# Spreading the bias rows of a decoder layer with four products on 32 array rows each

## The chip, the cores and the metric

The kernel runs on all 8 NeuronCores of one Trainium2 chip. Each core works on two of the sixteen sequences; nothing is exchanged between cores. The metric is the device time in microseconds (us) of the slowest core.

## The reference, cut to what matters

One decoder layer on 16 sequences of 112 tokens, width 256, three sublayers one after the other, each followed by a layer norm:

```
x = ln(x + linear_attention_block(x))        # b_out, gamma, beta, b1, b2; 16 heads, 64 features, elu(.)+1
x = ln(x + differential_cross_attention(x, ctx))   # ctx is 16 x 375 x 256; bp, lq1, lk1, lq2, lk2, subln_w
x = ln(x + causal_attention_and_moe(x))      # ln1_w, ln2_w; 8 experts, top 2
```

Twelve small vectors are used along the width of the rows of tokens: `b_out`, `gamma`, `beta`, `b2`, `bp`, `ln1_w`, `ln2_w` (256 each), `subln_w` (16) and `lq1`, `lk1`, `lq2`, `lk2` (8 each), 1840 numbers in all. Since tokens lie on the partitions, each vector has to stand on all 112 partitions before an engine can add or multiply by it.

## The kernel before, in words

The two sequences of a core are called A and B. Every engine has a list written out by hand (`TENSOR_ORDER`, `VECTOR_ORDER`, `SCALAR_ORDER`, `GPSIMD_ORDER`) that names stages in the order in which that engine issues them; the generators of the engine's block yield a stage's name and then its waits and instructions, and the function `together` interleaves them by the list. An engine works strictly through its own list; between engines there are only semaphores.

The 1840 numbers arrive as one array `rows`. GpSimd first clears the tile `ROWL` (112 partitions x 460, a part of `ACC`, L525). ScalarE's queue then issues one DMA (L640) that lays the array into the tile as four rows of 460. TensorE spreads them: the product k has as its stationary operand the column k of the identity matrix, repeated to 112 columns, and as its moving operand `ROWL`, so that each of its 112 output rows is row k. The four products go to four PSUM banks (`RB`, L385): `PM[:,1]`, `PM[:,2]`, `PS[:,2]`, `PS[:,3]`. They stand at two places of TensorE's list, products 0 and 1 in the stage `rows0` between `A.k` and `A.q`, products 2 and 3 in `rows1` between `A.kf0` and `A.ctxT0`. ScalarE copies the first two from PSUM into `ROW` (`rows0_sb`, L653, ahead of `A.k_sb` on its list), VectorE the last two (`rows1_sb`, L825, behind `A.kf_sb`). A product is float32, and each product shows in the profile as two TensorE instructions with two weight loads; all products made by the helper `product` carry its line, L1185.

Around them lie these stages of sequence A: `A.k`, `A.q`, `A.v` are the projections (weights by DMAs, `q_loaded`, `v_loaded`; the value weights are issued at L466); `A.kf0` makes the key features from `k_sb` with four products on 64 array rows each, in pairs on the two halves of the partitions; ScalarE (L693, L696) and VectorE (L900, `A.kf_sb`) turn them into elu(.)+1. Behind `A.kf_sb` VectorE has `rows1_sb`, the constants `sel` (L832 to L835, twelve casts and two reductions), `A.qf_sb` (L904) and `A.kv_sb` (L910). On TensorE follow `A.ctxT0`, `A.ctxT1` (transposes of the context, L1234, L1235; they wait for the context, for `v_sb` and for `rows_a`), `A.qf0`, `A.kv0`, `A.kv1` (waits for `A.kf_sb`), `A.xk0`, `A.xk1` (keys of the context), `B.xT` (waits for `rows_d`), and `A.at0`, which waits for `A.kv_sb` and `A.qf_sb`.

Where a product has fewer than 128 array rows or output columns, the rows or columns that it occupies follow from the partitions of its operands. The causal attention's value stage (L1528, `cpv`) is such a place: four products of 448 columns, each with 32 output columns of the array, behind each other.

Of the kernel before, what the change touches and what calls it, by code (L numbers as in the profile page):

```python
# [20 lines left out]
NB, S, D = BATCH // CORES, 112, 256  # L21
# [15 lines left out]
Q = 32  # L37
# [96 lines left out]


TENSOR_ORDER = """
A.xT A.k rows0 A.q A.v A.kf0 rows1 A.ctxT0 A.ctxT1 A.qf0 A.kv0 A.kv1 A.xk0 A.xk1 B.xT A.at0 A.at1 B.k B.q A.atT B.v A.wo B.kf0
A.xv0 B.qf0 A.x1T A.xv1 A.h0 A.h1 A.h2 A.h3 A.w2_0 A.w2_1 A.w2_2 A.w2_3 B.kv0 B.kv1 A.xv2 B.at0 B.at1 B.ctxT0 A.x2T B.ctxT1 B.atT
A.xq0 A.xq1 B.wo B.xk0 A.stack0 B.xk1 B.x1T A.first0.0 A.first0.1 B.h0 A.first0.2 B.h1 B.xv0 A.first0.3 A.first0.4 B.h2 A.first0.5
A.stack1 A.first0.6 A.first0.7 B.h3 A.first0.8 B.xv1 A.first0.9 A.first0.10 A.turn0.0 B.xv2 A.first0.11 B.w2_0 B.w2_1 A.first0.12  # L140
# [79 lines left out]
def decoder_layer(nc, io, out):  # L220
    with ExitStack() as ctx:
        def sb(name, shape, dt=F32):
            return ctx.enter_context(nc.sbuf_tensor(name, shape, dt))
# [4 lines left out]
        def sm(name):  # L228
            return ctx.enter_context(nc.semaphore(name))
# [39 lines left out]
        ROWL = ACC.rearrange("p u d -> p (u d)")[:, 0:N_ROW // 4]  # L269
# [13 lines left out]
        ident = sb("ident", [P, P])  # L283
# [101 lines left out]
        RB = [PM[:, 1], PM[:, 2], PS[:, 2], PS[:, 3]]  # L385
# [41 lines left out]
        late_loaded, rows_loaded, pd_loaded = sm("late_loaded"), sm("rows_loaded"), sm("pd_loaded")  # L427
        rows_ps, rows_a, rows_d = sm("rows_ps"), sm("rows_a"), sm("rows_d")
# [208 lines left out]
        @block.scalar  # L637
        def _(act):
            act.wait_ge(pool_set, 1)
            act.dma_start(ROWL[0:4, :], io["rows"].rearrange("(k n) -> k n", k=4)).then_inc(rows_loaded, 16)  # L640

            def constants():
                yield "pd_sb"
# [168 lines left out]
        def _(dve):  # L812

            def constants():
                yield "init"
                dve.wait_ge(consts_set, 1)
                dve.tensor_reduce(FOLD[:], ident[:].rearrange("p (a r) -> p r a", r=Q), AX, ALU.add).then_inc(sel_set, 1)
                dve.tensor_reduce(BLOCK[:], ident[:].rearrange("p (b d) -> p b d", d=HD), AX, ALU.add).then_inc(sel_set, 1)
                dve.wait_ge(sel_set, 2)
                dve.tensor_reduce(PLACE[:], BLOCK[:].rearrange("p (a i) -> p i a", i=4), AX, ALU.add).then_inc(sel_set, 1)  # L820
                yield "rows1_sb"
                dve.wait_ge(rows_ps, 2)
                n = N_ROW // 4
                for k in range(2, 4):
                    ins = dve.tensor_copy(ROW[:, k * n:(k + 1) * n], RB[k][0:S, 0:n])  # L825
                ins.then_inc(rows_d, 1)
                yield "sel"
                dve.wait_ge(pool_set, POOL_SET)
                for g, rows in enumerate(rows_of):
                    for view, slots in ((SQ_HI, (1, 2)), (SQ_LO, (3,))):  # L830
                        for slot in slots:
                            dve.tensor_copy(view[rows, g, rows_of[slot]], FOLD[rows, :]).then_inc(sel_set, 1)  # L832
                dve.tensor_reduce(HEADS[:], FOLD[:].rearrange("p (j d) -> p j d", j=G), AX, ALU.add).then_inc(sel_set, 1)
                dve.wait_ge(sel_set, SEL_SET - 1)
                dve.tensor_reduce(HEADS[maxrows, :], FOLD[maxrows, 0:MAXROWS].rearrange("p (t j) -> p j t", t=2), AX, ALU.add  # L835
                                  ).then_inc(sel_set, 1)
                yield "lam0"
                dve.wait_ge(rows_a, 1)
                dve.wait_ge(rows_d, 1)
                dve.tensor_tensor(LPR[:], LQK[:, 0::2, :], LQK[:, 1::2, :], ALU.mult).then_inc(lam_step, 1)  # L840
                dve.wait_ge(lam_step, 1)
                dve.tensor_reduce(LSUM[:], LPR[:], AX, ALU.add).then_inc(lam_step, 1)
                yield "lam2"
                dve.wait_ge(lam_step, 3)
                dve.scalar_tensor_tensor(LAM[:], LEXP[:, 0:1], LAMBDA_INIT, LEXP[:, 1:2], ALU.add, ALU.subtract).then_inc(lam_step, 1)


                dve.tensor_scalar(SUBW[:], SUBW[:], (LAMBDA_INIT - 1.0) * HD ** 0.5, None, ALU.mult).then_inc(lam_step, 1)

                dve.tensor_scalar(R["ln2_w"][:], R["ln2_w"][:], D ** 0.5, None, ALU.mult).then_inc(lam_step, 1)  # L850
                dve.wait_ge(lam_step, 6)
# [285 lines left out]
            def gates():  # L1137
                def add(q):
                    e = UNITS[q].expert
                    for u in UNITS[q].seqs:  # L1140
                        yield f"m{q}.acc{u}"
                        n = sums_to(q, u)
                        dve.wait_ge(down_ps, q + 1)
                        if u not in [v for _, v, _ in ADDS[:n - 1]]:
                            dve.wait_ge(causal_root[u], 1)
                            dve.wait_ge(causal_step[u], CAUSAL_STEPS)
                        if n > 1:
                            dve.wait_ge(added, n - 1)
                        dve.scalar_tensor_tensor(ACC[:, u, :], PS[0:S, bank_of(q, u), 0:D], WF[:, e, u:u + 1], ACC[:, u, :], ALU.mult,
                                                 ALU.add).then_inc(added, 1)  # L1150

                for q in range(N_UNITS + 1):
                    if q < N_UNITS:
                        yield f"m{q}.hg"
                        gate, up = (PM[:, 2 * (q % 2) + half, 0:EC * S] for half in range(2))
                        dve.wait_ge(tanh_sb, q + 1)
                        dve.scalar_tensor_tensor(HG[q % 2][:], TH[q % 2][:], 1.0, gate, ALU.add, ALU.mult).then_inc(hg_sb, 1)  # L1157
                        yield f"m{q}.gu"
                        dve.wait_ge(hg_sb, q + 1)
                        if q >= 2:  # L1160
                            dve.wait_ge(down_ps, q - 1)
                        dve.scalar_tensor_tensor(GU[q % 2][:], HG[q % 2][:], 0.5, up, ALU.mult, ALU.mult).then_inc(g_sb, 1)
                    if q and completes(q - 1):
                        yield from add(q - 1)

            def norm(u):
# [9 lines left out]
                dve.tensor_scalar(O[u][:], ACC[:, u, :], MV[:, u, 0:1], RSTD[:, u:u + 1], ALU.subtract, ALU.mult).then_inc(normed, 1)  # L1176

            pipeline(keys, linear, maxima, nothing, tail, causal, nothing, constants, gates=gates, norm=norm)

        @block.tensor  # L1180
        def _(pe):
            def product(o, parts):

                for t, (l, r) in enumerate(parts):
                    ins = pe.matmul(o, l, r, start=(t == 0), stop=(t == len(parts) - 1))  # L1185
                return ins
# [9 lines left out]
            def constants():  # L1196

                n = N_ROW // 4
                for k in range(4):
                    if k % 2 == 0:  # L1200
                        yield f"rows{k // 2}"
                        pe.wait_ge(rows_loaded, 16)
                    ins = product(RB[k][0:S, 0:n], [(ident[0:S, k:k + 1].to_broadcast([S, S]), ROWL)])
                    if k % 2:
                        ins.then_inc(rows_ps, 1)

            def transposes(src, u, bank, done, part=lambda c: slice(c, None, DC)):

# [384 lines left out]
            def idle():  # L1593
                for gap, times in IDLE.items():
# [9 lines left out]
                    warm(times)  # L1604

            pipeline(keys, linear, maxima, softmax, tail, causal, constants=constants, gates=gates, idle=idle, stacks=stacks, turns=turns)


# [63 lines left out]
```

## Time and profile before

| | |
|---|---|
| median of 3 runs | 226.63 us (226.63 to 227.85) |
| the profiled execution | 226.82 us, of which the slowest core's span is 225.1 us |
| spans of the 8 cores | 222.6 to 225.1 us |
| TensorE (PE) busy | 212.4 us, 94% of the span |
| VectorE (DVE) / ScalarE (ACT) / GpSimd (POOL) busy | 126.3 / 97.8 / 38.5 us |
| DMA | 26.05 MB, mean 116 GB/s |

Times in rows are us from the start of the core's span, durations in us unless marked ns. PE is TensorE's matmuls, PEld its weight loads, SPq and ACTq the queues on which SyncE and ScalarE issue DMAs. A row of the timeline merges instructions of one line and form that follow each other: start, length of the whole group, engine, line, output<-inputs, the shapes, and the count. Matmul records include the way through the array, so that each is longer than the distance to the next start; the distances between starts tell the rate. In brackets stands idle time of that engine before the row and what ended it.

### The profile page before, as it was taken

Reading aid. Unit: us, or ns where it says so; the run is one execution under the profiler, and the core shown is the slowest. Engines: PE = TensorE matmul, PEld = TensorE weight load, DVE = VectorE, ACT = ScalarE, POOL = GpSimd, SP = SyncE. Lnnn points to the kernel's source line nnn. Section 1 sums busy time; section 2 is a strip of 40 time slices with the busy share of each in tenths; the row PEclk is TensorE's granted clock in tenths of the full one; section 3 lists DMA queues with packets and bytes.
Section 4 is the critical chain, followed back from the end, with each engine's and each line's share of the span. In section 5 each row is a group of like instructions: output and inputs, shape, how many; then the busy total and the mean of one; then the engine's idle time right before and its main releaser. Section 6 shows DMA issues by size and latency. Waiting matters only on the chain.

```text
span 225.1 us, 4117 instructions; the slowest of 8 cores (222.6 to 225.1 us)
## 1 busy us (share of the span) xinstructions
PE 212.4 (94%) x1605; PEld 173.6 (77%) x1605; DVE 126.3 (56%) x322; ACT 97.8 (43%) x228; POOL 38.5 (17%) x72
## 2 busy tenths in 40 slices
PE   6999999899999999799989899999999999999991
PEld 6776888888985777456547798787899999999980
DVE  1049551926669877997993564774452525253223
ACT  0735185036497797876898212393201011000000
POOL 8953020402001211212002322000200000000001
PEclk9999999969999999999999999999999999999998
DMA  6999630000567931600000702453700163351001
GB/s 130 262 316 294 175 91 3 1 0 22 131 209 266 293 133 17 262 3 1 3 1 0 281 1 86 197 194 100 268 1 0 26 256 135 147 210 69 3 0 41
DMA packets 9887, 26.05 MB, mean 116 GB/s; under 512 B 1870, under 2 KB 5906, under 8 KB 8332
## 3 DMA queue, kind: packets, MB, share of 16 engines
q1 hardware_dynamic: 9706, 25.40, 35.4%
q10 hardware_dynamic: 162, 0.39, 0.6%
q8 instruction: 13, 0.21, 0.4%
q14 instruction: 6, 0.05, 0.1%
HBM read 23.25 MB, written 0.23 MB: 104 GB/s over the span
## 4 chain that ended last, share of the span: by engine, by line
PE 68%; issue 12%; DVE 10%; ACT 7%; POOL 1%; POOLq 0%
PE psum L1185 33%; PE psum L1568 8%; PE psum L1436 5%; PE psum L1405 4%; PE psum L1358 3%; PE psum L1449 3%; ACT QS L738 3%; PE psum L1210 2%; DVE MX L973 2%; PE psum L1507 2%; PE psum L1194 2%; DVE sel L832 1%; PE psum L1486 1%; DVE SM L1075 1%; PE psum L1419 1%
## 5 line engine op out<-in xcount | busy, mean ns | idle before, releaser
L973 DVE TENSOR_REDUCE MX<-psum 112x1 f32<-112x375 f32 x64 | 33.2, 543 | 9.6 <-PE psum L1405 9.4
L760 ACT ACTIVATE TH<-psum 128x448 f32<-128x448 f32 x16 | 8.7, 543 | 55.6 <-PE psum L1185 55.6
L1157 DVE SCALAR_TENSOR_TENSOR HG<-TH,psum 128x448 f32<-128x448 f32 x16 | 9.9, 620 | 35.0 <-ACT TH L760 35.0
L1185 PE MATMUL psum<-H2T,FF_RAW 128*128 128x112 f32 (+1 forms) x192 | 28.0, 302 | 0.0
L1185 PEld LDWEIGHTS psum<-H2T,FF_RAW 128*128 128x128 f32 x192 | 26.9, 191 | 0.6 <-ACT H2T L803 0.3
L749 ACT ACTIVATE STAGE<-psum 125x448 f32<-125x448 f32 x48 | 23.7, 540 | 4.1 <-PE psum L1436 3.4
L1405 PE MATMUL psum<-KS,QS 128*112 128x376 f32 x64 | 22.9, 400 | 0.8 <-DVE MX L973 0.5
L1436 PE MATMUL psum<-QS,KS 128*125 128x448 f32 x48 | 17.6, 416 | 1.4 <-ACT QS L738 0.9
L1185 PE MATMUL psum<-H2T,LATE_RAW 128*128 128x112 f32 x128 | 15.5, 275 | 0.0
L1405 PEld LDWEIGHTS psum<-KS,QS 128*112 128x112 f32 x64 | 10.7, 176 | 6.0 <-DVE MX L973 3.4
L1185 PEld LDWEIGHTS psum<-H2T,LATE_RAW 128*128 128x128 f32 x128 | 15.2, 192 | 0.2
L569 POOL TENSOR_TENSOR SMX<-SMX,MHALF 112x8 f32<-112x8 f32 (+1 forms) x6 | 8.0, 1330 | 39.3 <-DVE SMX L1015 31.2
L1185 PE MATMUL psum<-H2T,IN_RAW 128*128 128x112 f32 (+1 forms) x96 | 14.0, 300 | 0.0
L1185 PEld LDWEIGHTS psum<-H2T,IN_RAW 128*128 128x128 f32 x96 | 13.6, 191 | 0.5
L1436 PEld LDWEIGHTS psum<-QS,KS 128*125 128x125 f32 x48 | 8.3, 186 | 5.5 <-ACT STAGE L749 2.7
L738 ACT ACTIVATE QS<-psum,HEADS 32x224 fp32r<-32x224 f32 x32 | 11.4, 427 | 2.1 <-PE psum L1419 1.9
L1449 PE MATMUL psum<-STAGE,XV 125*32 125x112 f32 x384 | 12.3, 263 | 0.0
L1449 PEld LDWEIGHTS psum<-STAGE,XV 125*32 125x32 f32 x384 | 8.8, 109 | 3.6 <-issue 2.1
L633 POOL TENSOR_TENSOR RSTD<-VE,MHALF 112x1 f32<-112x1 f32 x2 | 1.2, 596 | 60.1 <-DVE VE L1173 60.1
L782 ACT ACTIVATE big<-big,SM 112x112 f32<-112x112 f32 x32 | 9.7, 377 | 2.9 <-DVE SM L1075 2.7
L729 ACT ACTIVATE QS<-psum,HEADS 128x448 fp32r<-128x448 f32 x16 | 9.4, 631 | 3.0 <-PE psum L1185 3.0
L677 ACT ACTIVATE TT<-psum 128x224 f32<-128x224 f32 x10 | 3.5, 355 | 16.2 <-PE psum L1210 16.2
(212 smaller groups left out, 391.3 us busy)
## 6 DMA issues: line engine op xcount, KB each, us to landing
FF_RAW<-in_w13P SPq DMA_DIRECT2D x6, 1024.0 KB, 6.2
IN_RAW<-in_w13P SPq DMA_DIRECT2D x3, 1024.0 KB, 6.1
KS<-KHL SPq DMA_DIRECT2D x24, 94.0 KB, 2.3
LATE_RAW<-in_w13P SPq DMA_DIRECT2D x2, 1024.0 KB, 6.5
PD_RAW<-in_e_w2P SPq DMA_DIRECT2D x3, 512.0 KB, 7.0
KV_RAW<-in_e_w2P SPq DMA_DIRECT2D x3, 512.0 KB, 6.9
CTX_RAW<-in_e_w2P SPq DMA_DIRECT2D x3, 512.0 KB, 7.0
FF_RAW<-in_w1T SPq DMA_DIRECT2D x1, 1024.0 KB, 9.1
```

The lines of the kernel that those rows point to most:

```text
L729: act.activation(QS[n % 2][:, :, j, :], PS[:, 2 * u + 1, 0:G * S].rearrange("p (g q) -> p g q", g=G), ACT.Copy, scale=HEADS[:, j:j + 1]).t ...
L738: ins = act.activation(QS[n % 2][maxrows, 2 * p:2 * p + 2, j, :], TB[q][maxrows, 0:2 * S].rearrange("p (g q) -> p g q", g=2), ACT.Copy, sc ...
L749: act.activation(PT[g % 2][:, kc, :], score_bank(u, c, k)[0:KT, 0:G * S], ACT.Exp).then_inc(pt_sb, 1)
L760: act.activation(TH[q % 2][:], PM[:, 2 * (q % 2), 0:EC * S], ACT.Tanh, scale=0.5).then_inc(tanh_sb, 1)
L782: ins = act.activation(v, v, ACT.Exp, bias=small(u, 112 + NKV * t + r))
L973: dve.tensor_reduce(MX[:, G * g + j:G * g + j + 1], MB[u][c][h % 2][0:S, 0:SK], AX, ALU.max, negate=True).then_inc(mx, 1)
L1157: dve.scalar_tensor_tensor(HG[q % 2][:], TH[q % 2][:], 1.0, gate, ALU.add, ALU.mult).then_inc(hg_sb, 1)
L1185: ins = pe.matmul(o, l, r, start=(t == 0), stop=(t == len(parts) - 1))
L1405: pe.matmul(MB[u][c][h % 2][0:S, 0:SE], QS[n % 2][:, g, j, :], KS[u][:, g % 2, 2 * c + g // 2, :], start=True, stop=True).then_inc(s_ps, 1)
L1436: pe.matmul(score_bank(u, c, k)[0:KT, 0:G * S], KS[u][:, g % 2, 2 * c + g // 2, kc * KT:(kc + 1) * KT], QS[n % 2][:, g].rearrange("p j q - ...
L1449: ins = pe.matmul(PM[rows_of[j], 3, g * S:(g + 1) * S], XV[u][:, kc, at:at + Q], PT[g % 2][:, kc, j * S:(j + 1) * S], start=(kc == 0), sto ...
L1568: ins = pe.matmul(PS[0:S, bank_of(q, unit.seqs[u]), 0:D], g[:, f, u, :], w2[:, chunk, :], start=(chunk == 0), stop=(chunk == EC - 1))
```

## The change

The DMA lays the four rows of 460 on the partitions 0, 32, 64 and 96 in place of 0 to 3. The product k then takes only the partitions 32k to 32k+31 (the last one 96 to 111) of the identity and of `ROWL`, so that it sits on 32 rows of the array (the last on 16). All four are issued one behind the other in `rows0`; the stage `rows1` on TensorE's list and its wait are gone. The semaphore `rows_ps` is raised once, by the last product, and both copies wait for 1. The copies on ScalarE and VectorE and their places in the lists stay. The banks stay.

```diff
 TENSOR_ORDER = """
-A.xT A.k rows0 A.q A.v A.kf0 rows1 A.ctxT0 A.ctxT1 A.qf0 A.kv0 A.kv1 ...
+A.xT A.k rows0 A.q A.v A.kf0 A.ctxT0 A.ctxT1 A.qf0 A.kv0 A.kv1 ...
...
-            act.dma_start(ROWL[0:4, :], io["rows"].rearrange("(k n) -> k n", k=4)).then_inc(rows_loaded, 16)
+            act.dma_start(ROWL[0:3 * Q + 1:Q, :], io["rows"].rearrange("(k n) -> k n", k=4)).then_inc(rows_loaded, 16)
...
                 yield "rows1_sb"
-                dve.wait_ge(rows_ps, 2)
+                dve.wait_ge(rows_ps, 1)
...
                 n = N_ROW // 4
+                yield "rows0"
+                pe.wait_ge(rows_loaded, 16)
                 for k in range(4):
-                    if k % 2 == 0:
-                        yield f"rows{k // 2}"
-                        pe.wait_ge(rows_loaded, 16)
-                    ins = product(RB[k][0:S, 0:n], [(ident[0:S, k:k + 1].to_broadcast([S, S]), ROWL)])
-                    if k % 2:
-                        ins.then_inc(rows_ps, 1)
+                    at = slice(Q * k, min(Q * k + Q, S))
+                    first = ident[at, Q * k:Q * k + 1]
+                    ins = product(RB[k][0:S, 0:n], [(first.to_broadcast([at.stop - at.start, S]), ROWL[at, :])])
+                ins.then_inc(rows_ps, 1)
```

## Rows read from the trace of the kernel before

**Rows 1.** The list of the cores: span and mean granted TensorE clock.

```profile
core 4: 223.0 us, clock 0.996
core 5: 225.1 us, clock 0.988
core 7: 224.5 us, clock 0.987
```

**Rows 2.** Timeline of TensorE's matmuls on core 5, the first 23 us.

```profile
7.80 1.81 PE L1185 MATMUL psum<-ACC,ident 112*112 112x460 f32 x4
9.45 1.04 PE L1185 MATMUL psum<-TT,IN_RAW 128*128 128x112 f32 x8
10.33 1.03 PE L1185 MATMUL psum<-IN_RAW,TT 128*112 128x256 f32 x4
11.29 1.12 PE L1185 MATMUL psum<-PD_RAW,HT 64*112 64x256 f32 x8
12.34 1.80 PE L1185 MATMUL psum<-ACC,ident 112*112 112x460 f32 x4
13.97 0.51 PE L1234 MATMUL psum<-ident,CTX_RAW 125*128 125x125 f32 x3
...
16.45 1.97 PE L1185 MATMUL psum<-VA,big 112*128 112x34 f32 x16
...
21.85 1.76 PE L1185 MATMUL psum<-KVB,big 128*112 128x34 f32 x16 [0.38 <-DVE KVB L910]
```

**Rows 3.** Chain of waits of core 5: start, length, what.

```profile
12.45 1.03 ACT big L693
...
13.51 1.07 ACT big L696
...
14.60 1.23 DVE big L900
15.82 1.09 DVE ROW L825 x2
...
20.19 1.09 DVE big L904
```

**Rows 4.** Timeline of TensorE, narrow windows in `A.kf0`, core 5.

```profile
11.59 0.38 PE L1185 MATMUL psum<-PD_RAW,HT 64*112 64x256 f32 x2
...
11.81 0.38 PE L1185 MATMUL psum<-PD_RAW,HT 64*112 64x256 f32 x2
...
12.02 0.38 PE L1185 MATMUL psum<-PD_RAW,HT 64*112 64x256 f32 x2
```

**Rows 5.** Timeline of TensorE, narrow windows at L1528 (`B.cpv`), core 5.

```profile
152.41 0.58 PE L1528 MATMUL psum<-big,CV 112*32 112x448 f32 x4
...
152.81 0.56 PE L1528 MATMUL psum<-big,CV 112*32 112x448 f32 x4
...
153.30 0.47 PE L1568 MATMUL psum<-CTX_RAW,GU 128*112 128x256 f32 x1
```

**Rows 6.** The value weights (L466): issue on core 5, issue to landing, core 5.

```profile
3.25 0.43 SPq L466 DMA_DIRECT2D IN_RAW<-in_w_qkvT  x1
...
IN_RAW<-in_w_qkvT SPq DMA_DIRECT2D x1, 256.0 KB, 5.3
```

**Rows 7.** The same landing time on core 7, where L466 is issued at 3.25.

```profile
IN_RAW<-in_w_qkvT SPq DMA_DIRECT2D x1, 256.0 KB, 6.5
```

**Rows 8.** Timeline of TensorE, first matmuls of `A.v` on core 7, then core 4.

```profile
9.86 1.08 PE L1185 MATMUL psum<-IN_RAW,TT 128*112 128x256 f32 x4
...
9.68 1.12 PE L1185 MATMUL psum<-IN_RAW,TT 128*112 128x256 f32 x4 [0.18 <-DMA IN_RAW<-in_w_qkvT]
```

**Rows 9.** Table by stretches, core 5: PE, PEld, DVE, ACT, POOL busy, clock, DMA.

```profile
42.00:44.00 2.00, 1.60 (x17) 1.48 (x16) 1.90 (x6) 0.00 (x0) 0.86 (x3) 1.00 0.02 4
...
46.00:48.00 2.00, 2.00 (x11) 1.99 (x11) 0.00 (x0) 1.05 (x2) 0.00 (x0) 0.50 0.00 0
```

**Rows 10.** The page's strip of 40 slices: DMA share, in tenths.

```profile
DMA  6999630000567931600000702453700163351001
```

More of the change, by code:

```diff
@@ L136 @@
 TENSOR_ORDER = """
-A.xT A.k rows0 A.q A.v A.kf0 rows1 A.ctxT0 A.ctxT1 A.qf0 A.kv0 A.kv1 A.xk0 A.xk1 B.xT A.at0 A.at1 B.k B.q A.atT B.v A.wo B.kf0
+A.xT A.k rows0 A.q A.v A.kf0 A.ctxT0 A.ctxT1 A.qf0 A.kv0 A.kv1 A.xk0 A.xk1 B.xT A.at0 A.at1 B.k B.q A.atT B.v A.wo B.kf0
 A.xv0 B.qf0 A.x1T A.xv1 A.h0 A.h1 A.h2 A.h3 A.w2_0 A.w2_1 A.w2_2 A.w2_3 B.kv0 B.kv1 A.xv2 B.at0 B.at1 B.ctxT0 A.x2T B.ctxT1 B.atT
```

## The prediction, made before the kernel was run

> **What bounds the kernel now.** I read the list of cores first: the time is set by core 5 with 225.1 us, followed by core 7 with 224.5 [rows 1]. Then the timeline of TensorE around the two places of the change, to see what each product costs and who follows it [rows 2], and the chain of waits of core 5 over the same 22 us, to see whether TensorE or another engine carries the end there [rows 3]. TensorE is busy nearly throughout, but it is not what the end hangs on everywhere. Up to the end of `A.kf0` the chain is TensorE's: `rows0` from 7.80 to 9.45, `A.q` to 10.33, `A.v` to 11.29, `A.kf0` to 12.34 [rows 2]. Behind it the chain leaves TensorE: ScalarE's two passes over the key features (12.45, 13.51), VectorE's `A.kf_sb` (14.60), the copies of `rows1_sb` (15.82), then the casts of `sel` up to `A.qf_sb` at 20.19 [rows 3]. It returns to TensorE at 21.85, where `A.at0` has waited 0.38 us for VectorE's `A.kv_sb` [rows 2]. So of the two stages with bias products, `rows0` lies on the chain and `rows1` (12.34 to 13.97) lies beside it, under ScalarE and VectorE.
>
> **Removed: the stage `rows1`.** It held TensorE for 13.97 - 12.34 = 1.63 us [rows 2]. After it TensorE reaches `A.kv0` at 16.45, while the features it needs are ready at 14.60 + 1.23 = 15.83; it is 0.6 us late today. With 1.63 us less it would be early and wait. And the start of `A.at0` at 21.85 is VectorE's, not TensorE's. So the 1.63 us turn into idle time, in front of `A.kv0` and in front of `A.at0`. I cost the removal at nothing. What covers it is VectorE's row of work from 14.60 to 21.85; were that gone, up to the full 1.63 us would come.
>
> **Changed: four products in `rows0` in place of two.** Today two products are four instructions in 9.45 - 7.80 = 1.65 us, 0.41 each; none overlaps another [rows 2]. Now there are eight. The question is how many of the four row groups of the array work at once.
> - Nearest row for row groups: `A.kf0` has four products, eight instructions, on the two halves of the array rows. They start in pairs, at 11.59, 11.81 and 12.02, 0.22 us apart for 256 columns [rows 4]; the first pair starts at 11.29 and the next stage at 12.34, so the first and last steps are 0.30 and 0.32 us, some 0.2 us over the steady steps together [rows 2, 4]. Two groups run fully side by side.
> - Nearest row for four groups: `B.cpv` puts four products of 448 columns on four column groups. Four instructions start at 152.41, the other four at 152.81, the next stage at 153.30: 0.89 us for eight [rows 5]. At 460 columns that is 0.91 us.
> - Taking the distance of `cpv` for the width and the ends of `kf0` for the switch: 2 x 0.39 + 0.2 = 0.98. Between 0.91 and 0.98 I take 0.95 us.
>
> That is 1.65 - 0.95 = 0.70 us less in `rows0`, although it does twice the work. Bounds: if only two groups overlap, four steps of 0.39 + 0.2 = 1.76, 0.1 us more than now; if none do, 8 x 0.41 = 3.3, 1.65 us more. The best case is 0.91, a gain of 0.74.
>
> **What the 0.70 us reaches.** The bias copies of ScalarE wait for the last product and lie ahead of `A.k_sb`; the end of the last product moves by the same 0.7 us as TensorE's next start, so their lead on `A.kf0` stays. `A.q` would start at 8.75, `A.v` at 9.63 on core 5, and its weights landed at 3.25 + 5.3 = 8.55 [rows 6]: fine. On core 7, however, they land at 3.25 + 6.5 = 9.75 [rows 7], and `A.v` starts there at 9.86 already today [rows 8]; on core 4 it starts at 9.68 and has waited for just this DMA. On such a core `A.v` cannot move. So core 5 goes from 225.1 to 224.4, core 7 stays at 224.5 and becomes the slowest: of 0.70 us about 0.6 are left.
>
> **Moved.** No DMA is added; the one of the rows has the same four rows on other partitions, nothing in cost. The semaphore is raised once in place of twice, both copies read what was ready long before: `rows1_sb` follows `A.kf_sb` at 15.82 and is not released by the products, neither now nor after. GpSimd's bias additions follow the same copies and shift with them. ScalarE issues the load of the second context when the transposes are done, up to 0.70 + 1.63 = 2.3 us earlier; the DMA queues still carry weights then. The first loads are over by the end of slice 6, about 34 us, with nothing in slices 7 to 10 [rows 10], and from 21.85 on what follows is tied to events, not to fixed times. So a gain at `A.at0` should reach the end.
>
> **Sum**, against the profiled execution (226.82 us): -0.6 gives 226.2; the median of the runs stands 0.19 us under that execution, so the forecast is **226.1 us** for the median.
>
> **Rivals.**
> - *Strict order of starts.* The two instructions of a product share their row group, so the second waits for the first; if the next product may not start ahead of it, the groups work as a staircase: five steps, 5 x 0.39 + 0.2 = 2.15, 0.5 us more than now, hence about 227.1. Against it speak the three pairs of `A.kf0` and the two fours of `cpv`, which would then be a staircase too [rows 4, 5]. The Trainium skill ("TensorE: Matmul & The Clock Gate", Part 3, Packing small matmuls) says that matmuls start and end strictly in program order. By that rule this rival's 227.1 would be the time; the trace's pairs and fours do not look like a staircase. Chance of this rival 0.05.
> - *Two groups at once, or the first weights everywhere late*: nothing moves, 226.6 to 226.7. Only two groups have been seen side by side in rows of the array, each with full-width output to a bank of its own; four banks written at once by row groups no row shows. Chance 0.17.
> - *Row groups one after the other* (the other side): eight steps, `A.kf0` is 1.65 us later on every core and nothing behind it can win that back: 228.3, slower by 0.7%. It decides from `rows0` longer than 1.65 us on. The pairs in `A.kf0` speak against it. Chance 0.03.
> - *The clock.* On core 5 the granted clock falls to its lower level (0.50, which is 1.2 GHz) in 46 to 48 us; ahead of that TensorE was idle 0.4 us in 42 to 44 and worked on narrow products [rows 9]. Core 4 kept its clock (mean 0.996) and ends at 223.0 with `A.v` at 9.68; core 7 did not (0.987) and ends at 224.5 with `A.v` at 9.86 [rows 1, 8]: of 1.5 us, 0.2 are the start, 1.3 the clock. The change makes TensorE idle about 1 us ahead of `A.kv0` and 0.7 us ahead of `A.at0`, beside products of 34 columns. Should the clock fall there on one core, that core ends 1.3 us later: 227.4. Chance 0.08. The opposite, that no core loses its clock near 46 us any more, gives 226.1 - 1.3 = 224.8; chance 0.04.
> - *The whole of TensorE's saving counts*, 0.70 + 1.63 = 2.33 us: 224.3. The wait of `A.at0` for VectorE speaks against it. Chance 0.04.
>
> The forecast itself has the remaining 0.59.
>
> **Range and chances.** The main case with its bounds is 225.6 to 226.5; with the cases of no movement and the staircase above, and part of the clock's below, 8 in 10 are held by **225.1 to 227.3**. About 1% is what a measurement of this kernel can tell from no change, here 224.4 to 228.9. Under 224.4 lies the last rival and part of the clock's lucky case: 0.05. Over 228.9 only a serial array together with a second fall of the clock: 0.02. Within 1%: 0.93.
>
> **What would show it.** In the changed profile: eight matmuls of 112 columns by 460 in `rows0`, in two groups of four starts some 0.4 us apart, and `A.q` 0.9 to 1.0 us behind their first; no such matmul behind `A.kf0`; new idle time of TensorE ahead of L1185 `VA,big` (released by VectorE L900) and a longer one ahead of `KVB,big`, near 21.2 us. Eight separate starts would prove the serial rival, five steps the staircase. A clock below 1.00 between 15 and 30 us would show the clock's. I am wrong in the size if the slowest core is one whose `A.v` waits for its DMA past 9.9 us.

## The result, and the profile after

The changed kernel takes 229.12 us in the median of 4 runs (227.90 to 230.54), the kernel before 226.97 beside it; the ratio is 1.0094 with an interval of 1.0053 to 1.0135. It is slower by about 0.9%, where 226.1 us had been forecast. The profiled execution of the changed kernel took 227.90 us and is the fastest of the four, so that its trace shows less of the loss than the median. Executions in which a whole die (four of the eight cores) ran slow are left out of all ratios and counts of cores below, and the ratios also leave out three single ones that took over 1.5% more than the fastest of their kernel (229.77 us of the kernel before, 231.48 of e6, 229.58 of e8).

The list of the cores shows the first difference: nearly all have lost clock; before, cores 5 and 7 stood at 0.988 and 0.987 and core 4 at 0.996 [rows 1], and no core was lower.

```profile
core 0: 224.6 us, clock 0.980
...
core 2: 223.2 us, clock 1.000
...
core 4: 226.0 us, clock 0.973
core 5: 226.0 us, clock 0.973
```

What the change does in `rows0` came as forecast. These are narrow windows of TensorE's timeline on core 4: four of the eight instructions start at 6.87 to 6.89, the other four at 7.35 to 7.37, and `A.q` follows at 7.84, 0.97 us behind the first (1.65 before [rows 2]).

```profile
6.87 0.65 PE L1185 MATMUL psum<-ACC,ident 32*112 32x460 f32 x4
...
7.35 0.56 PE L1185 MATMUL psum<-ACC,ident 32*112 32x460 f32 x4
...
7.84 0.36 PE L1185 MATMUL psum<-TT,IN_RAW 128*128 128x112 f32 x1
```

Then the same timeline from `A.v` to `A.at0`, core 4 first, the slowest one.

```profile
9.04 1.12 PE L1185 MATMUL psum<-IN_RAW,TT 128*112 128x256 f32 x4
10.09 1.12 PE L1185 MATMUL psum<-PD_RAW,HT 64*112 64x256 f32 x8
...
14.68 2.51 PE L1185 MATMUL psum<-VA,big 112*128 112x34 f32 x16 [0.79 <-DVE big L900]
17.00 5.36 PE L1185 MATMUL psum<-CTXT,KV_RAW 128*128 128x376 f32 x8
...
22.53 1.79 PE L1185 MATMUL psum<-KVB,big 128*112 128x34 f32 x16
```

Core 2, the one that kept its clock throughout, and behind it core 0:

```profile
9.86 1.12 PE L1185 MATMUL psum<-IN_RAW,TT 128*112 128x256 f32 x4 [1.14 <-DMA IN_RAW<-in_w_qkvT]
...
15.50 1.97 PE L1185 MATMUL psum<-VA,big 112*128 112x34 f32 x16 [0.87 <-DVE big L900]
17.31 2.77 PE L1185 MATMUL psum<-CTXT,KV_RAW 128*128 128x376 f32 x8
...
21.36 1.76 PE L1185 MATMUL psum<-KVB,big 128*112 128x34 f32 x16 [1.09 <-DVE KVB L910]
```

```profile
9.55 1.03 PE L1185 MATMUL psum<-IN_RAW,TT 128*112 128x256 f32 x4
...
16.91 4.47 PE L1185 MATMUL psum<-CTXT,KV_RAW 128*128 128x376 f32 x8
...
21.41 1.67 PE L1185 MATMUL psum<-KVB,big 128*112 128x34 f32 x16
```

Core 6 is a case of its own:

```profile
10.70 1.12 PE L1185 MATMUL psum<-IN_RAW,TT 128*112 128x256 f32 x4 [2.04 <-DMA IN_RAW<-in_w_qkvT]
11.75 1.97 PE L1185 MATMUL psum<-PD_RAW,HT 64*112 64x256 f32 x8
...
17.18 2.28 PE L1185 MATMUL psum<-VA,big 112*128 112x34 f32 x16 [0.40 <-DVE big L900]
```

The reader should see three things on cores 4, 2 and 0. TensorE now waits 0.8 to 0.9 us for VectorE ahead of `A.kv0` (`VA,big`), where it was late before. The keys of the context (`CTXT,KV_RAW`), the same eight instructions, take 2.77, 4.47 or 5.36 us. And the wait of 1.09 us ahead of `A.at0`, which core 2 shows, is gone on the other two: the longer keys have eaten it up. On core 6 `A.v` waited 2.04 us for its weights, and the clock fell right behind that, before `A.kv0` was reached (0.50 from 12 to 15 us, so that `A.kf0` takes 1.97 us in place of 1.12); a second fall followed near 19 us, with a wait of only 0.40 us ahead of `A.kv0`.

The table by stretches of core 4 says why the keys are longer. Its columns are busy time of PE, PEld, DVE, ACT, POOL, then the granted clock, the DMA share and GB/s.

```profile
14.00:16.00 2.00, 1.32 (x12) 1.32 (x12) 1.97 (x7) 1.97 (x3) 0.69 (x3) 0.99 0.97 320
16.00:18.00 2.00, 2.00 (x8) 1.71 (x8) 1.97 (x5) 0.33 (x1) 1.97 (x3) 0.50 0.98 297
18.00:20.00 2.00, 2.00 (x4) 1.12 (x4) 1.90 (x10) 0.00 (x0) 0.00 (x0) 0.50 1.09 237
20.00:22.00 2.00, 2.00 (x4) 0.90 (x3) 0.47 (x2) 0.00 (x0) 0.00 (x0) 0.50 1.00 308
22.00:24.00 2.00, 2.00 (x18) 1.84 (x16) 1.17 (x2) 0.80 (x1) 0.00 (x0) 0.81 0.82 285
```

Right behind the idle time in 14 to 16 us the granted clock goes to 0.50, its lower level of 1.2 GHz, and stays there beyond 22 us. Seven of the eight cores show such a fall between 11 and 24 us, no core of the kernel before does. From the start of `A.v` to that of `A.at0` core 2 needs 11.50 us, core 0 with a shorter fall (0.87, 0.50 and 0.78 in the three stretches from 16 to 22) 11.86, core 4 with the long one 13.49; core 5 of the kernel before 11.52 [rows 2]. From `A.at0` to the end core 2 needs 201.8 us, core 0 203.2 and core 4 203.5, the kernel before on core 5 203.2. Cores 1 and 6, which like core 2 have no fall near 46 us, need 201.7. So behind `A.at0` hardly anything new is lost (0.3 us on core 4), and the 1.4 us between core 2 and core 0 are the known fall near 46 us. Up to `A.at0` a short fall costs 0.4 us and a long one 2.0 us. With eight cores the slowest mostly has a long one, or two: in the four runs its mean clock was 0.973, 0.973, 0.973 and 0.968.

The profiled execution loses only 0.9 us (226.0 against 225.1) although its slowest core has a long fall. The reason is the start: `A.v` began at 9.04 on core 4, 1.3 us earlier than on core 5 of the kernel before (10.33). Had it begun at 10.33, core 4 would have ended at about 227.3 us; this is an estimate from the two rows. In two of the other three executions the slowest core had the same mean clock of 0.973 and took 227.4 and 227.3 us, which fits, but no trace shows when `A.v` began there.

### The profile page after: what moved, and what is told of

Same layout as the page of the kernel before. It is cut to its first block, busy times and chain, and to the rows that moved or that the text cites. A ratio compares the mean times of both kernels' runs of the same rounds, so it can differ in the third digit from the quotient of the medians.

```text
span 226.0 us, 4117 instructions; the slowest of 8 cores (222.7 to 226.0 us)
## 1 busy us (share of the span) xinstructions
PE 212.7 (94%) x1605; PEld 173.6 (77%) x1605; DVE 126.1 (56%) x322; ACT 97.7 (43%) x228; POOL 38.5 (17%) x72
## 4 chain that ended last, share of the span: by engine, by line
PE 68%; issue 11%; DVE 8%; ACT 7%; DMA 3%; SPq 1%; POOL 0%; POOLq 0%
PE psum L1185 35%; PE psum L1568 8%; PE psum L1436 5%; PE psum L1405 4%; PE psum L1358 3%; PE psum L1449 3%; DMA IN_RAW<-in_w_qkvT 3%; ACT QS L738 3%; PE psum L1210 2%; DVE MX L973 2%; PE psum L1507 2%; PE psum L1486 1%; DVE SM L1075 1%; PE psum L1419 1%; DVE big L1071 1%
```

## The experiments

All ratios are to the kernel before, run beside them on the same chip; they compare means, so they are not exactly the quotients of the medians. The last two columns count cores whose clock fell between 11 and 29 us in the profiled execution, and cores with a mean clock under 0.983 in all executions counted. In the traces such a mean is the mark of more than the one fall near 46 us. It misses cores that have an early fall and none near 46 us (core 1 of the changed kernel stood at 0.989), and it does not tell where the falls lie.

| kernel | median us | ratio (interval) | cores with an early fall | clock under 0.983 |
|---|---|---|---|---|
| before | 226.97 to 227.29 | 1 | 0 of 8 | 0 of 184, 3 of 208, 0 of 192 |
| changed | 229.12 | 1.0094 (1.0053 to 1.0135) | 7 of 8 | 22 of 32 |
| e1_keep_dense | 227.61 | 1.0011 (0.9981 to 1.0041) | 1 of 8 | 5 of 80 |
| e2_four_full | 231.31 | 1.0165 (1.0127 to 1.0203) | 5 of 8 | 22 of 32 |
| e3_tiled_pairs | 228.62 | 1.0077 (1.0055 to 1.0098) | 6 of 8 | 13 of 32 |
| e4_light_filler | 228.48 | 1.0052 (1.0033 to 1.0071) | 3 of 8 | 25 of 80 |
| e5_pair_then_full | 227.21 | 1.0006 (0.9970 to 1.0042) | 0 of 8 | 5 of 80 |
| e6_pair_full_v_first | 226.93 | 1.0002 (0.9974 to 1.0029) | 0 of 8 | 3 of 96 |
| e7_before_v_first | 227.28 | 1.0013 (0.9989 to 1.0037) | 0 of 8 | 1 of 96 |
| e8_light_long | 227.34 | 1.0017 (0.9988 to 1.0046) | 1 of 8 | 4 of 80 |
| e9_pairs_sel_late | 226.27 | 0.9965 (0.9939 to 0.9991) | 0 of 8 | 3 of 96 |
| e10_before_sel_late | 226.41 | 0.9977 (0.9952 to 1.0003) | 0 of 8 | 0 of 80 |
| e11_after_sel_late | 228.21 | 1.0050 (1.0033 to 1.0067) | 7 of 8 | 37 of 48 |

### Is it the missing stage behind `A.kf0`, or the row groups?

The theory: TensorE's clock falls because the stage `rows1` is no longer there to fill the time in which TensorE waits for VectorE. The main rival: products on row groups, or the earlier stages, cost something themselves.

**e1_keep_dense**, the changed kernel with products 2 and 3 made once more at the old place:

```diff
+                yield "rows1"
+                for k in range(2, 4):
+                    ins = product(RB[k][0:S, 0:n], [(ident[0:S, Q * k:Q * k + 1].to_broadcast([S, S]), ROWL)])
+                ins.then_inc(rows_ps, 1)
```

> The changed kernel with one thing added: behind A.kf0, where rows1 stood, products 2 and 3 are made a second time on the full array (1.6 us of dense work whose result is already there). Theory (the clock): the changed kernel lost its time because TensorE's clock fell behind A.kf0, for want of this dense work; with it back the granted clock is 1.00 from 10 to 30 us on nearly all cores, as it was before, the gain of 0.7 us in rows0 stays, and the time is 226.1 us (ratio to the kernel before 0.996). Rival 1 (the four row groups or the earlier stages themselves cost): the added work can only cost, the clock still falls on most cores, 228 to 230 us. Rival 2 (the late value weights): the clock is kept, but A.v waits for its DMA, 226.6 to 227.

Work was added, and the time fell from 229.12 to 227.61 us; the intervals of the two ratios do not overlap. On seven of eight cores the clock stays up; the eighth (core 5) falls in spite of it, and its keys are again the ones to pay:

```profile
15.82 1.97 PE L1185 MATMUL psum<-VA,big 112*128 112x34 f32 x16
17.62 4.47 PE L1185 MATMUL psum<-CTXT,KV_RAW 128*128 128x376 f32 x8
```

The rival on row groups falls as the main cause: the four row groups are still there, and the cores under 0.983 went from 22 of 32 to 5 of 80. Those 5 are still more than the kernel before has; more on them below. The 226.1 us of the theory were not reached: the ratio 1.0011 leaves room for at most 0.2% of gain. Where that gain is, the second set of experiments asks.

**e2_four_full**, the kernel before with all four products on the full array in `rows0`; no row groups, no work removed, only moved:

```diff
-A.xT A.k rows0 A.q A.v A.kf0 rows1 A.ctxT0 ...
+A.xT A.k rows0 A.q A.v A.kf0 A.ctxT0 ...
```

> The kernel before with all four products on the full array in rows0 and nothing behind A.kf0: the same TensorE work as before, only moved, and no row groups. Theory (the clock): A.kf0 is 1.65 us later, TensorE is idle ahead of A.kv0 by about 0.8 us as in the changed kernel, and the clock falls between 15 and 22 us on most cores: 226.6 + 1.65 and 0.5 to 2 for the clock, 228.8 to 230.3 us. Rival (the clock falls because of work on row groups): no fall before 40 us, 228.3 us. Rival (dense work earlier keeps the clock as well as dense work later): the same 228.3.

231.31 us, above the 228.8 to 230.3 expected, and 4.0 us over the kernel before beside it. Of these, 1.4 us are `rows0` itself (8.12 to 11.21 for the eight instructions, against 1.65); the rest was not taken apart. Core 4 (TensorE's timeline) shows the idle time ahead of `A.kv0` and the long keys without a single product on a row group before `A.kf0`:

```profile
8.12 3.25 PE L1185 MATMUL psum<-ACC,ident 112*112 112x460 f32 x8
...
17.64 3.02 PE L1185 MATMUL psum<-VA,big 112*128 112x34 f32 x16 [0.86 <-DVE big L900]
20.47 5.10 PE L1185 MATMUL psum<-CTXT,KV_RAW 128*128 128x376 f32 x8
```

So the falls come without row groups too: what counts in the main is that work stands behind `A.kf0`. Not every core falls: cores 0, 1 and 7 keep their clock here, with the same wait (0.87 to 0.88 us).

### Must it be dense work, or just no idle time?

**e4_light_filler** and **e8_light_long** put transposes at the place, 8 and 14 of them; they turned out at 0.12 us each.

```diff
+                yield "rows1"
+                pe.wait_ge(s.q_sb, 1)
+                warm(8)        # e8: warm(14)
```

> The changed kernel with eight 128 x 128 transposes behind A.kf0 in place of the removed products: TensorE is busy for 1.7 us there, but with transposes. If being busy is what keeps the clock, it is 1.00 from 10 to 30 us and the time is 226.1 us. If it takes dense products, the clock falls as in the changed kernel, on most cores between 12 and 22 us, and the time is 228 to 230 us. Rival (row groups or earlier stages cost by themselves): 228 to 230 us at a clock of 1.00.

> The changed kernel with 14 transposes of 128 x 128 behind A.kf0 (about 1.6 us, as long as the stage rows1 was) in place of 8. All stages then lie as in e1_keep_dense, only the filler differs in kind. If the length of the filler is what counts (it takes the idle time away), no fall between 10 and 30 us on 7 or 8 cores and 227.2 to 227.6 us as e1. If dense products are needed, falls on 3 or more cores near 16 to 24 us and 228.5 us or more.

Eight transposes last 0.93 us, not the 1.7 of the expectation. They remove the wait ahead of `A.kv0`, and no core falls before 21 us. But the wait ahead of `A.at0` is up to 1.09 us long now, and behind it three cores fall. Core 6, timeline of TensorE:

```profile
15.48 1.97 PE L1185 MATMUL psum<-VA,big 112*128 112x34 f32 x16
17.29 2.77 PE L1185 MATMUL psum<-CTXT,KV_RAW 128*128 128x376 f32 x8
...
21.35 1.99 PE L1185 MATMUL psum<-KVB,big 128*112 128x34 f32 x16 [1.09 <-DVE KVB L910]
23.15 3.10 PE L1185 MATMUL psum<-TT,IN_RAW 128*128 128x112 f32 x13
```

With 14 transposes the stages lie as in e1, the waits are 0.4 to 0.55 us at `A.at0` on the cores that keep their clock and none at `A.kv0`, and the outcome is that of e1: 227.34 against 227.61 us, one core with a fall in each, and 4 and 5 of 80 cores under 0.983. For the clock the transposes did as well here as the float32 products. The Trainium skill ("TensorE: Matmul & The Clock Gate", Part 4, PE-mode transpose) says that transposes do not count as busy in the way products do. Its example is bf16, while these transposes are float32; e8 shows no such difference, and the measurement decides.

**e3_tiled_pairs** has two products on row groups at each of the two places, so that `rows1` lasts 0.98 us in place of 1.63.

```diff
                 for k in range(4):
+                    if k == 2:
+                        ins.then_inc(rows_ps, 1)
+                        yield "rows1"
```

> Products 0 and 1 on 32 array rows in rows0, products 2 and 3 on 32 rows each in rows1: rows1 takes 0.98 us in place of 1.63, which leaves about 0.2 us idle ahead of A.kv0 and 0.9 to 1.0 ahead of A.at0. Theory (falls of the clock grow with the idle time beside the narrow products): fewer falls than in the changed kernel (7 of 8 cores), more than in e5 (none of 8), and a time between: 227.5 to 228.5 us. Rival (any shortening of rows1 costs the clock as removing it does): 229 us. Rival (only the removed stage as such matters): 227.2 us as e5.

228.62 us, above the range that the theory gave for it. There was no idle time ahead of `A.kv0`, against the 0.2 us expected, and 0.97 to 1.07 us ahead of `A.at0` on seven cores; behind that five of them fell, and one core (core 0) earlier. Core 5, timeline and table by stretches (PE busy, granted clock, DMA share, GB/s):

```profile
21.35 1.77 PE L1185 MATMUL psum<-KVB,big 128*112 128x34 f32 x16 [1.02 <-DVE KVB L910]
22.95 3.29 PE L1185 MATMUL psum<-TT,IN_RAW 128*128 128x112 f32 x14
```

```profile
20.00:22.00 2.00, 0.98 (x10) 1.00 1.05 270
22.00:24.00 2.00, 2.00 (x17) 0.74 1.05 231
24.00:26.00 2.00, 2.00 (x11) 0.50 1.06 214
```

A fall here is paid in full: from `A.at0` to the end core 2, which has no fall, needs 201.9 us, core 1 with this one fall 203.4, and core 5 with this one and the one near 46 us 205.0. So e3 is, within the intervals, as bad as the changed kernel, although it lost only 0.65 us of work in `rows1`.

### Where is the gain of `rows0`?

**e5_pair_then_full** keeps `rows1` as it was, on the full array, and puts only products 0 and 1 on row groups.

```diff
+                for k in range(2):
+                    at = slice(Q * k, Q * k + Q)
+                    ins = product(RB[k][0:S, 0:n], [(ident[at, Q * k:Q * k + 1].to_broadcast([Q, S]), ROWL[at, :])])
```

> Products 0 and 1 on 32 array rows each in rows0, products 2 and 3 on the full array in rows1 behind A.kf0 as before. Theory (the clock): rows0 takes 0.98 us in place of 1.65 with two groups as well as with four, rows1 keeps its 1.63 us of dense work, the clock stays at 1.00 from 10 to 30 us, 226.1 us. Rival (late value weights or something else takes the gain): 226.6 to 227 us. Rival (row groups cost the clock): falls between 12 and 22 us, 228 us or more.

No early fall in the profiled execution, `rows0` takes 0.96 us, and still the ratio is 1.0006. On five cores `A.v` waited for its weights, 0.30 to 0.92 us. Core 2, the slowest of that execution with 225.2 us:

```profile
10.05 1.12 PE L1185 MATMUL psum<-IN_RAW,TT 128*112 128x256 f32 x4 [0.92 <-DMA IN_RAW<-in_w_qkvT]
```

**e6_pair_full_v_first** and **e7_before_v_first** issue these weights ahead of the second x, on e5 and on the kernel before.

```diff
-            sp.dma_start(X[1][:], io["x"][1, :, :]).then_inc(x_loaded[1], 16)
             sp.dma_start(W["w_qkvT"][:, :, 2 * D:3 * D], w_qkv[:, :, 2 * D:3 * D]).then_inc(v_loaded, 16)
+            sp.dma_start(X[1][:], io["x"][1, :, :]).then_inc(x_loaded[1], 16)
```

> e5_pair_then_full with one more edit: SyncE issues the DMA of A.v's weights ahead of the one of the second sequence's x (0.5 us earlier). In e5 five of eight cores waited 0.3 to 0.9 us at A.v for that DMA. Theory (the gain of rows0 is lost at the late weights): the waits shrink by 0.4 us or go, A.kf0 follows at 10.1 to 10.8 us on the slowest cores, and the time is 0.3 to 0.7 us below the kernel before (ratio 0.997 to 0.9985). Rival (the gain is lost to the clock near 46 us and not to the DMA): ratio 1.000 to 1.001 as in e5.

> The kernel before with that DMA edit alone. Its A.v waits for the weights on few cores, so both theories expect no gain beyond 0.2 us: ratio 0.999 to 1.000. If it gains as much as e6, the early products in rows0 are worth nothing.

Neither shows a gain (1.0002, 1.0013). In e6 the wait has not gone: cores 0, 2, 4 and 6 still waited 0.48 to 1.06 us at `A.v`, one of them (core 4) until 10.26. So the edit did not take the cause away, and the theory that the late weights eat the gain is supported by the waits in the traces, but not shown by a run without them. The lower ends of the intervals of e5 and e6 lie at 0.9970 and 0.9974, so a gain of 0.6 us (0.3%) is only just not excluded.

The clocks of all executions tell of a second loss. e1, e5, e6 and e8 have the short `rows0` and full work behind `A.kf0`. In 13 of their 42 executions a core had a mean clock under 0.983, and each time such a core was the slowest; in the kernel before it was 3 of 73. The five executions of e1 without such a core have a mean of 226.90 us, against 227.38 for the kernel before. They are picked by their outcome, so this hints at a gain of `rows0` and does not prove it. So the clock takes a part of that gain even where `rows1` is filled. Whether these falls come from the row groups, from waits for the late weights (as on core 6 of the changed kernel) or from the earlier times stays open: no run separates the three.

### Does the idle time come from VectorE's chain?

**e9_pairs_sel_late**, **e10_before_sel_late** and **e11_after_sel_late** move VectorE's constants `sel` out of the chain that `A.kv_sb` waits in, to a place where VectorE is idle.

```diff
-A.xT_sb init A.v_sb A.kf_sb rows1_sb sel A.qf_sb A.kv_sb B.xT_sb ...
+A.xT_sb init A.v_sb A.kf_sb rows1_sb A.qf_sb A.kv_sb B.xT_sb ...
-... B.kf_sb B.qf_sb A.sum2 ...
+... B.kf_sb B.qf_sb sel A.sum2 ...
```

> e3_tiled_pairs with VectorE's constants sel (3.3 us, first needed near 58 us) moved from ahead of A.qf_sb to behind B.qf_sb, where VectorE is idle for 5 us. Theory (VectorE's chain up to A.kv_sb is what turned TensorE's saved time into idle time, and that idle time costs the clock): A.at0 starts right behind B.xT, 1.0 us earlier than in e3, no idle time ahead of it, no fall of the clock near 23 us, and the time is 0.8 to 1.4 us below the kernel before (ratio 0.994 to 0.9965). Rival (the clock falls for the narrow products and not for the idle time): falls near 23 us as in e3, ratio 1.003 or more. Rival (another engine holds A.at0 next, ScalarE's A.qf_exp): at0 only 0.3 us earlier, ratio 1.00.

> The kernel before with that move of sel alone. TensorE is the later one at A.at0 by then: it starts at 21.47 in place of 21.85 on the slowest core, 0.4 us gained, ratio 0.998. If the move of sel is all that e9 gains by, this gives the same ratio as e9.

> The changed kernel with that move of sel. The idle time ahead of A.at0 goes, the 0.87 us ahead of A.kv0 stays, since it comes from A.kf_sb. Theory: the clock still falls between 12 and 20 us on 3 or more cores, and there is no slack at A.at0 any more to absorb it; 1.1 us gained and 1 to 3 us lost on the slowest core, 227.5 to 229 us. Rival (the falls in the changed kernel come from the wait at A.at0): no falls, 225.5 us.

e9 is e3 with this one move, and goes from 228.62 to 226.27 us, ratio 0.9965, at the upper end of the 0.994 to 0.9965 expected, the only version whose whole interval lies under the kernel before. `A.at0` follows its forerunner at once on five cores and after at most 0.36 us on the others; no core falls in 11 to 29 us. Core 5:

```profile
14.98 1.97 PE L1185 MATMUL psum<-VA,big 112*128 112x34 f32 x16
...
19.59 1.67 PE L1185 MATMUL psum<-KVB,big 128*112 128x34 f32 x16
```

Most of that is the move of `sel`: alone, on the kernel before, it gives 0.9977 as expected, and the difference of e9 and e10 (0.9965 and 0.9977) is inside the intervals. What the smaller bias stages add is at most a few tenths of a us, and not shown. e11, the changed kernel with the move, keeps the wait of 0.87 us ahead of `A.kv0` and with it the falls on 7 of 8 cores. Its one core without a fall, core 6, went from `A.v` to `A.at0` in 10.16 us, against 11.52 on core 5 of the kernel before: that is what the change and the move give together while the clock stays up. Core 7:

```profile
15.04 3.20 PE L1185 MATMUL psum<-VA,big 112*128 112x34 f32 x16 [0.88 <-DVE big L900]
```

Over all profiled executions the early falls lie where the long waits lie: behind the one ahead of `A.kv0` (changed, e2, e11) and behind the one ahead of `A.at0` (e3, e4). The exceptions are one core each in e1, e3 and e8, and core 6 of the changed kernel.

## Why the prediction was wrong, point by point

- **`rows0`**: forecast 0.95 us, measured 0.97 with two lots of four starts 0.48 us apart. Right; neither the staircase nor the serial rival took place. Two products take the same two steps (0.96 us in e5). The strict order of starts of which the Trainium skill speaks ("TensorE: Matmul & The Clock Gate", Part 3, Packing small matmuls) did not cost what the staircase rival made of it: four instructions start within 0.02 us of each other and `rows0` did not take 2.15 us. Which instruction of which product starts first the trace does not tell.
- **The removal of `rows1`, "costed at nothing": this is the step that failed.** That TensorE's 1.63 us would turn into waits for VectorE was right, in place and size (0.87 us ahead of `A.kv0`, up to 1.09 ahead of `A.at0`; about 1 and 0.7 forecast). But the waits were priced at zero, while they cost the granted clock on most cores: 22 of 32 had a mean under 0.983, and a long fall took 2.0 us up to `A.at0`. e1 and e8 show it by filling the time again, and e9 by taking the wait of e3 away.
- **The clock rival** was named with its place and was the right one, with a chance of 0.08 where it had to be the main case. Its price of 1.3 us came from one short fall near 46 us in a stretch without slack, and there it was about right (1.4 us by the rows from `A.at0` to the end). A short fall in the changed kernel cost only 0.4, as the slack ahead of `A.at0` took the rest; the long fall, which no row of before shows, cost 2.0, and the slowest of eight cores has the worst of them. The rows of before held a warning that was read too lightly, and in part wrongly. The 0.4 us of idle time read from the stretch 42 to 44 [rows 9] are a part of one wait of 0.58 us, between 34-column products and transposes. This is the row on core 5:

```profile
44.18 0.60 PE L1234 MATMUL psum<-ident,CTX_RAW 125*128 125x125 f32 x3 [0.58 <-DVE XV L883]
```

The other cores have the same wait, and five of the eight fell behind it. The change made two such places with waits up to twice as long.

- **The late weights**: `A.v` waited 1.14 us on core 2 and 2.04 us on core 6, where it started at 10.70, later than the 9.9 us named as the bound. The forecast left 0.6 of the 0.70 us; e1 and e5 show 1.0011 and 1.0006, so that little or nothing of it is there. The term was mis-sized: it took the landing times of one execution, while they differ from core to core and run to run by over 1 us. How the lost gain divides between the late weights and the clock is not shown.
- **The whole saving of TensorE**: refused for the wait at `A.at0`, rightly: with VectorE's chain shortened in e9, and only then, a version with smaller bias stages was faster than the kernel before, and most of that gain is the move of `sel` itself (e10).
- The range of 225.1 to 227.3 us did not hold 229.12, which lies above even the 228.9 us beyond which the prediction put 0.02; as a ratio the loss of 0.94% is just within the 1%. The sum as written (226.2 less 0.19) gives 226.0 and not 226.1, which changes nothing.

## What to carry to other kernels

Before a stage that lies "beside the path" is taken from TensorE, ask what TensorE will do in its place: if the answer is to wait, the price may be not zero but the clock of what follows. Here the waits that cost it stood next to narrow products; that the narrowness matters was not tried by itself. Work that fills a wait can be worth keeping (e1 makes two products twice and is faster than the version that does not), better still is to shorten the chain that makes TensorE wait, as e9 does. And in a program on eight cores a loss that comes on some cores is a loss of nearly every run, while a gain that one core misses, for a DMA that lands late, is no gain.

## What the runs showed of the hardware

- Four float32 products with 112 x 460 results on 32 array rows each, to four banks, take 0.97 us together; two of them 0.96 us (e5), two on the full array 1.63 to 1.65 and four 3.09 (e2). Going from two row groups to four cost 0.01 us.
- The granted clock fell after waits of 0.7 to 1.1 us beside short stretches of 34-column products, and not on every core with the same waits: 7, 5, 3 of 8 cores had an early fall in the changed kernel, e2 and e4. What tells these cores apart was not tried. One core each in e1 and e8 fell near 18 us without any wait; that stays open.
- Waits of 0.9 to 1.5 us ahead of `A.v`, with products of 112 columns before and 256 columns behind, went without a fall on core 2 of the changed kernel (1.14 us), core 0 of e1 (1.09), core 2 of e3 (1.53) and core 4 of e6 (1.06); only the one of 2.04 us on core 6 of the changed kernel had one.
- For holding the clock, 1.6 us of transposes did as well as 1.6 us of float32 products (e8 and e1).
